# Scan states copied earlier, attention stacks loaded in the split, roots and norms reordered

## The edit

In the scan, ScalarE's copy of the first eight states comes before the first three experts' rows instead of after the next three experts' first half. The products of lot 14 are written to a buffer of their own in SX, so they don't wait for the sums of lot 13, nor do those of lot 15 wait for the sums of lot 14. Attention's q and k stacks and its va tile now belong to the layer; GpSimd fills them with their constants at the start of the split, and SyncE loads the first three stacks after the stores of batches 2, 3 and 4. The zeroing of the experts' rows in DRAM goes in two halves from a tile of half the size. TensorE makes the scores of slots 0 and 1 before the first expert's list. In both norm-and-split phases ScalarE makes the roots (Exp) two batches ahead and VectorE the norms one ahead.

```diff
+        aside = K["SX"][:, 0:2 * HP * N * N].rearrange("p (k e m v) -> p k e m v", k=N, e=2, v=N)
+        def products(n):
+            return aside if n == LOTS - 2 else prod
...
-                g.wait_ge(Y["yo"], n)
+                if n == LOTS - 2:
+                    g.wait_ge(S["laid"][0], LOTS // 2)
+                else:
+                    g.wait_ge(Y["yo"], min(n, LOTS - 2))
...
             experts_in(0)
+            copy_out(0, 0)
             experts_out(0)
...
-                copy_out(n, 0)
+                if n:
+                    copy_out(n, 0)
...
+            for b in range(BUFFERS):
+                g.memset(qs[:, b].rearrange("p h t -> p (h t)").bitcast(U32), 0).then_inc(Q["blank"], 1)
+                g.memset(ks[:, b].rearrange("p h t -> p (h t)").bitcast(U32), 0x3F803F80).then_inc(Q["blank"], 1)
+            g.memset(K["va1"][:], 1.0).then_inc(Q["ones"], 1)
...
+                if b == 2:
+                    sp.wait_ge(Q["blank"], 2 * BUFFERS)
+                    for n in range(N):
+                        sp.wait_ge(stored[n], 16)
+                if 2 <= b < 2 + BUFFERS:
+                    load_stacks(sp, Pd, 0, (b - 2) * GH, GH, qs[:, b - 2], ks[:, b - 2], Q["stacked"], 16)
+            sp.wait_ge(Q["stacked"], BUFFERS * 16 * 2 * len(RUNS))
...
-            listed(0)
             for s in range(SLOTS + 4):
                 if s < SLOTS:
                     scores(s)
+                if s == 1:
+                    listed(0)
...
+            inverse(0)
+            inverse(1)
             for t in range(B + 2):
-                if t < B:
-                    inverse(t)
+                if t + 2 < B:
+                    inverse(t + 2)
...
-            for t in range(B + 1):
-                if t < B:
-                    normed(t)
-                if t:
-                    rest(t - 1, 0)
-                    rest(t - 1, 1)
-                    values(t - 1)
+            normed(0)
+            normed(1)
+            for t in range(1, B + 1):
+                if t + 1 < B:
+                    normed(t + 1)
+                rest(t - 1, 0)
+                rest(t - 1, 1)
+                values(t - 1)
```

More of the change, by code:

```diff
@@ L518, in given_sums, with turned @@
             return run[:, n % 2, 2:2 * HP + 1:2, :, :, 1]
-        def turned(e, rows):
-            return prod[:, :, e, rows].rearrange("p k m v -> p m v k")
+        aside = K["SX"][:, 0:2 * HP * N * N].rearrange("p (k e m v) -> p k e m v", k=N, e=2, v=N)
+        def products(n):
+            return aside if n == LOTS - 2 else prod
+        def turned(n, e, rows):
+            return products(n)[:, :, e, rows].rearrange("p k m v -> p m v k")
         def by_r(n, e, rows):
@@ L589, in output @@
                 g.wait_ge(Y["hist"], 2 * n + (1 if rows == LOW else 2))
-                g.wait_ge(Y["yo"], n)
-                g.tensor_tensor(turned(e, rows), hist[:, n % 2, rows], by_r(n, e, rows), ALU.mult).then_inc(Y["out"], 1)
+                if n == LOTS - 2:
+                    g.wait_ge(S["laid"][0], LOTS // 2)
+                else:
+                    g.wait_ge(Y["yo"], min(n, LOTS - 2))
+                g.tensor_tensor(turned(n, e, rows), hist[:, n % 2, rows], by_r(n, e, rows), ALU.mult).then_inc(Y["out"], 1)
             g.wait_ge(P["idx"], 1)
@@ L626, in sums @@
                 for k in range(N):
-                    last = pe.matmul(yo.rearrange("p (e m v) -> p e m v", e=2, v=N)[:, :, rows], cst("ident"), prod[:, k, :, rows],
+                    last = pe.matmul(yo.rearrange("p (e m v) -> p e m v", e=2, v=N)[:, :, rows], cst("ident"), products(n)[:, k, :, rows],
                                      start=(k == 0), stop=(k == N - 1))
@@ L762, in _ @@
             v.wait_ge(Y["hist"], 2 * LOTS)
-            v.wait_ge(Y["yo"], LOTS - 1)
-            v.tensor_tensor(turned(1, HIGH), hist[:, (LOTS - 1) % 2, HIGH], by_r(LOTS - 1, 1, HIGH), ALU.mult).then_inc(Y["late"], 1)
+            v.wait_ge(Y["yo"], LOTS - 2)
+            v.tensor_tensor(turned(LOTS - 1, 1, HIGH), hist[:, (LOTS - 1) % 2, HIGH], by_r(LOTS - 1, 1, HIGH), ALU.mult).then_inc(Y["late"], 1)
         @block.scalar
@@ L1280 @@
 SPAN = 2 * T + 256
+BUFFERS = 3
 def split_and_choose_phase(nc, K):
@@ L1297, in split_and_choose_phase @@
         tokened = sems(nc, ctx, "s1t", "stored", 2)["stored"]
+        Q = sems(nc, ctx, "s1q", "blank ones stacked")
+        qs, ks = K["qs1"], K["ks1"]
         ps = ctx.enter_context(nc.psum_tensor("s1_ps", [128, N, T], F32))
@@ L1314, in split_and_choose_phase @@
         tok = ctx.enter_context(nc.sbuf_tensor("cz_tok", [128, 2, 2, C + E1], F32))
-        zero = ctx.enter_context(nc.sbuf_tensor("cz_zero", [128, NT // 128 * C], F32))
+        zero = ctx.enter_context(nc.sbuf_tensor("cz_zero", [128, NT // 256 * C], F32))
         at = ctx.enter_context(nc.sbuf_tensor("cz_at", [128, 3, 256], I32))
@@ L1462, in _ @@
             sp.wait_ge(P["zero"], 1)
-            sp.dma_start(Acc.rearrange("(p r) c -> p (r c)", p=128), zero[:]).then_inc(P["zeroed"], 16)
+            for half in range(2):
+                sp.dma_start(Acc.rearrange("(p n r) c -> p n (r c)", p=128, n=2)[:, half], zero[:]).then_inc(P["zeroed"], 16)
             for b in range(B):
@@ L1468, in _ @@
                         store_tokens(b, n // 2)
-            sp.wait_ge(P["zeroed"], 16)
+                if b == 2:
[5 more added lines that the diff above has]
+            sp.wait_ge(Q["stacked"], BUFFERS * 16 * 2 * len(RUNS))
+            sp.wait_ge(P["zeroed"], 32)
             sp.wait_ge(P["lists"], 16 * len(K["loads"]))
@@ L2450, in attention_and_experts_phase @@
     H, D, DV = GROUPS * GH, 16, 8
-    BUF, SB = 2 * GH, 3
+    BUF, SB = 2 * GH, BUFFERS
     SLOTS, ALL = B * H, B * GROUPS
@@ L2457, in attention_and_experts_phase @@
     with ExitStack() as ctx:
-        S = sems(nc, ctx, "ta", "ready rows score power kept3 kept1 va av out eps num rec y")
-        R = sems(nc, ctx, "tar", "blank loaded", SB)
+        S = sems(nc, ctx, "ta", "rows score power kept3 kept1 va av out eps num rec y")
+        R = sems(nc, ctx, "tar", "loaded", SB)
         placed = sems(nc, ctx, "tap", "placed", 2)["placed"]
@@ L2472, in attention_and_experts_phase @@
         y = K["XN"][:, 6 * T:8 * T].rearrange("p (b c d) -> p b c d", b=2, c=4)
-        qs = ctx.enter_context(nc.sbuf_tensor("ta_qs", [128, SB, GH, T], BF16))
-        ks = ctx.enter_context(nc.sbuf_tensor("ta_ks", [128, SB, GH, T], BF16))
+        qs, ks, va = K["qs1"], K["ks1"], K["va1"]
         rows = ctx.enter_context(nc.sbuf_tensor("ta_rows", [2, 128 + T], BF16))
-        va = ctx.enter_context(nc.sbuf_tensor("ta_va", [128, NB, H, DV, 4], F32))
         pw = ctx.enter_context(nc.sbuf_tensor("ta_pw", [128, BUF, SPAN], F32))
@@ L2499, in stacks @@
                 b = G % SB
[L2500 to L2503, removed]
+                sp.wait_ge(S["score"], GH * (G - SB) + GH)
                 load_stacks(sp, Pd, G // GROUPS, G % GROUPS * GH, GH, qs[:, b], ks[:, b], R["loaded"][b], D)
@@ L2518, in place @@
                 sp.dma_start(den[32 * g:32 * g + 32, :], osb[1:128:4, p, :]).then_inc(placed[p], 16)
-            stacks(0)
-            stacks(1)
             weights(0)
-            stacks(2)
             for G in range(ALL):
@@ L2539, in scores @@
                 b = G % SB
-                if a == 0:
-                    pe.wait_ge(R["loaded"][b], LOADS * (G // SB + 1))
+                if a == 0 and G >= SB:
+                    pe.wait_ge(R["loaded"][b], LOADS * (G // SB))
                 if s >= 2:
@@ L2683, in experts @@
                     act.activation(d, fps[:], ACT.Identity, bias=W("ffb2")[:, e:e + 1]).then_inc(U["d"], 1)
-            act.wait_ge(S["ready"], 1)
             for s in range(SLOTS):
@@ L2712, in scatter @@
                                          y[:, u % 2, c, :], None, compute_op=ALU.add).then_inc(X["added"][u], 16)
[L2714 to L2719, removed]
             for u in range(XB):
@@ L3954, in network @@
             tile(layer, "LO", [128, 2, E1, 16], F32)
+            for n in ("qs1", "ks1"):
+                tile(layer, n, [128, BUFFERS, GH, T], BF16)
+            tile(layer, "va1", [128, NB, 16, 8, 4], F32)
             split_and_choose_phase(nc, K)
```

## What the kernel has to compute

```
x  = x + s * silu(g);  xn = layernorm(x)         # every layer
# layer 0: s is a recurrence over time, 16 heads of 8x8 states; g is 48 experts on chosen tokens
S  = S * exp(w) + (S @ kk) b^T + v k^T;  y = S @ r
# layer 1: s is causal attention on a Taylor feature map; g is 8 experts, 1024 tokens each
q, k = xn @ Wq, xn @ Wk;  S, I = top_k(sigmoid(xn @ Wg).T, k)
# layers 2, 3: attention on q, k, v of the normed x, and its softmax over keys or queries
```

## The kernel as it stood

| | PE | DVE | ACT | POOL |
|---|---|---|---|---|
| busy us | 2430.5 | 2177.2 | 1700.5 | 1012.6 |
| share of the span | 80% | 72% | 56% | 33% |

### Its profile

How to read it: one execution, slowest core, us unless ns; L and a number is a source line. 1 busy time by engine, 2 the same in 40 slices (tenths; PEclk the granted TensorE clock), 3 DMA queues, 4 the chain that set the end, 5 groups by cost and what they waited for, 6 DMA issues and landing times. The chain is left out here.

```text
span 3023.2 us, 37535 instructions
## 1 busy us (share of the span) xinstructions
PE 2430.5 (80%) x10280; PEld 1063.9 (35%) x10280; DVE 2177.2 (72%) x5978; ACT 1700.5 (56%) x3085; POOL 1012.6 (33%) x979
## 2 busy tenths in 40 slices
PE   6665478885769999769999989968778888868887
PEld 2211266662334444333333333323331111224443
DVE  6999499993675665555555646668659999567776
ACT  4455244533646666441211248845569999777775
POOL 0222589971244544140000024400020000038886
PEclk8777567767879999889999989989889999989999
DMA  3112676415366665331111123300031111011110
GB/s 127 56 56 70 156 131 112 87 25 139 120 169 125 114 128 110 110 110 32 27 32 32 27 44 93 84 4 0 0 110 42 44 44 44 21 34 35 39 39 25
DMA packets 295846, 211.39 MB, mean 70 GB/s; under 512 B 155320, under 2 KB 263784, under 8 KB 295144
## 3 DMA queue, kind: packets, MB, share of 16 engines
q1 hardware_dynamic: 257696, 191.80, 24.3%
q0 software_dynamic: 19712, 14.96, 3.8%
q10 hardware_dynamic: 18256, 2.52, 0.5%
HBM read 136.18 MB, written 62.52 MB: 66 GB/s over the span
## 5 line engine op out<-in xcount | busy, mean ns | idle before, releaser
L3103 ACT ACTIVATE ca_pw<-ca_ps,ca_mx 128x512 f32<-128x512 f32 x512 | 342.5, 930 | 9.0 <-DVE ca_mx L3139 9.0
L2977 DVE CUSTOM_DVE_ANT_0 mx_sums<-mx_ps,w_w2f 128x512 f32<-128x512 f32 (+3 forms) x512 | 220.4, 486 | 155.8 <-PE mx_ps L2955 155.8
L3139 DVE TENSOR_REDUCE ca_mx<-ca_ps 128x1 f32<-128x512 f32 x512 | 311.6, 680 | 1.2 <-PE ca_ps L3069 1.2
L2934 PE MATMUL gm_ps<-gm_h,w_w2f 128*128 128x512 f32 x512 | 245.4, 612 | 0.0
L3103 ACT ACTIVATION_READ_ACCUMULATOR ca_pw<-ca_ps,ca_mx 128x1 f32 x512 | 230.8, 451 | 0.0
L3069 PE MATMUL ca_ps<-qs,ks 128*128 128x512 bf16 x512 | 175.7, 395 | 49.7 <-ACT ca_pw L3103 33.1
L2665 ACT ACTIVATE ta_pw<-ta_ps,w_cst 128x1280 f32<-128x1280 f32 x128 | 168.0, 1321 | 35.3 <-PE ta_ps L2546 35.1
L3009 ACT ACTIVATE gm_h<-gm_ps,w_w2f 128x512 f32<-128x512 f32 x64 | 44.0, 688 | 253.2 <-PE gm_ps L2934 253.2
L2384 ACT ACTIVATE at_pw<-at_ps 128x1280 f32<-128x1280 f32 x128 | 154.8, 1236 | 29.4 <-PE at_ps L2349 29.3
L2804 DVE TENSOR_TENSOR ta_pw<-ta_pw,w_cst 128x384 f32<-128x384 f32 x128 | 70.7, 553 | 134.7 <-ACT ta_pw L2665 132.9
L2711 POOL DMA_INDIRECT Acc<-XN,f_idx x64 | 104.4, 1631 | 157.3 <-DVE XN L2775 142.6
(11 more groups left out here) (575 smaller groups left out, 6291.9 us busy)
## 6 DMA issues: line engine op xcount, KB each, us to landing
Pd<-s_p SPq DMA_DIRECT2D x48, 384.0 KB, 3.1
ex_w<-e_w SPq DMA_DIRECT2D x48, 256.0 KB
Qd<-rp_q SPq DMA_DIRECT2D x4, 2048.0 KB, 9.6
ss_ellb<-Rd SPq DMA_DIRECT2D x32, 256.0 KB, 3.3
ta_qs<-Pd SPq DMA_DIRECT2D x32, 192.0 KB
ta_ks<-Pd SPq DMA_DIRECT2D x32, 192.0 KB
Pd<-cs_p SPq DMA_DIRECT2D x16, 384.0 KB, 2.5
GX<-Qd SPq DMA_DIRECT2D x44, 128.0 KB
```

The lines of the kernel that those rows point to most:

```text
L2934: last = pe.matmul(mps[:, f, :], W(("h1", "h2")[n - 2])[:, j * 512 + f * 128:j * 512 + (f + 1) * 128], src[:, j, :], start=(j == 0), stop= ...
L2977: last = v.tensor_tensor_reduce(out=sums[:, u, at:at + n], in0=ps[:, u, at:at + n], in1=K["w2f"]("down")[:, T - n:T], scale=-1.0, scalar=3 ...
L3103: act.activation(pw[:, h % BUF, jk, :], ps[:, (h * NB + jk) % BANKS, :], ACT.Exp, bias=mx[:, h % H, jk:jk + 1], accum_out=z[:, h % H, jk:j ...
L3139: v.tensor_reduce(mx[:, h % H, jk:jk + 1], ps[:, q % BANKS, :], AX.X, ALU.max, negate=True).then_inc(S["top"], 1)
```

## Measured

Change in run time: -0.35%.

The changed kernel took 3018.94 us (median of 8 runs, 3015.44 to 3021.8) where the kernel before took 3028.81 us beside it (8 runs, 3023.74 to 3031.96). The ratio is 0.9965, with a 95% interval of 0.9956 to 0.9975: by the ratio about 10.6 us less, 7.6 to 13.3, and the medians lie 9.9 us apart.

The account below looks back on a forecast made before the run. The prediction took the scan's engines to turn together at about 20.4 us a lot and VectorE to pace attention's start and layer 2's norm-and-split; 0.5 + 6.5 + 2 + 2.3 + 2 = 13.3 us gave 3013 us, range 3004 to 3020.

Parts of the forecast that it names:

- the own buffer for lot 14's products: End of the scan: GpSimd's products start near 673.7 instead of 677.85 us, VectorE's last 4.09 us wait goes; 6.5 us gained.
- The first copy: Start of the scan: most of VectorE's 9.74 us wait moves to later copies; 0.5 us gained.
- Attention's start: Attention: scores come some 7 us earlier, but the experts' lists on VectorE then set the pace; 2 us gained.
- the step that the fills and loads cost nothing: Split: it ends with VectorE's counting, so its new fills and loads cost nothing.
- The rival: Split: fills and 18 stack loads delay its stores, some 8 us each, undoing everything: about 3029 us; chance of slower 0.04.
- Layer 2's norm-and-split: Layer 2: VectorE is full at about 4.1 us a batch; bubbles at the start, 1.51 us and the next, go: 2.3 us.
- Layer 3's norm-and-split: Layer 3: half of the 4.3 us of VectorE's waits goes; 2 us gained.

## Review

### Why the sum was near although three of its steps were not

The prediction was 3013 us, 13.3 us less than the 3026.3 us first measured, and faster. Measured were 10.6 us less, and 8.2 us less when the changed kernel was run again. The direction held and so did the largest step; three smaller steps counted gains that were not there or were smaller, and a loss of some 2 us was not foreseen. That the sum came out near is partly luck.

**The main cause: the own buffer for lot 14's products.** The step said that GpSimd's products of lot 14 no longer wait for TensorE's sums of lot 13, that the last copy then stops holding VectorE, and that the last product, sum and store follow, 6.5 us earlier. With this part alone in the kernel before, the time fell by 7.9 us (ratio 0.9974, interval 0.9963 to 0.9985), beside 10.6 and 8.2 us for the whole change. In the traces GpSimd's products start at 673.80 instead of 677.85 us, the last store is issued at 690.88 instead of 697.78 us, and the next phase's first load at 701.12 instead of 708.10 us: 7.0 us. VectorE's last wait for that copy fell from 4.09 to 0.72 us:

```profile
685.61 1.03 DVE L773 TENSOR_TENSOR XN<-XN,rs_lay 128x512 f32<-128x512 f32 x1 [0.72 <-ACT XN L792]
```

The gain lies at the end of a phase with a barrier behind it, so no later work of the scan can take it back, and the time with this part alone shows that it lasts to the end of the program. GpSimd's last product now starts 0.08 us after ScalarE's copy of VectorE's last states ends, which suggests that VectorE's last step now sets the scan's end. One effect was not in the step: TensorE's sums of lot 14 took 3.72 instead of 5.24 us, with a granted clock of 1.00 from 678 to 684 us, where in the kernel before TensorE stood 4.89 us ahead of them and had 0.57 from 682 to 686 us. But TensorE's last sums wait 2.63 us for GpSimd's product, so only their own 2.51 instead of 2.84 us count: 0.3 of the 7.0 us.

**The first copy: the mechanism was right, the 0.5 us wasn't there.** The step said that VectorE's 9.74 us wait would move to later copies, since ScalarE, with the experts, turns at the same 20.4 us a lot, and that 0.5 us would be left. It moved: 7.57 us at the next copy and 2.38 us right after, 9.95 us in all. With this part alone the kernel took 3027.37 us beside 3027.75 us. Here the longest wait in a loop whose engines all turn at one pace was worth nothing by itself.

**Attention's start: 2 us, of which 1.6 us are in the trace and none is seen in the time.** The step said that scores come earlier but the experts' lists on VectorE then set the pace, so only 2 us are gained. With the stacks in the split the first output came 8.13 us earlier (906.45 instead of 914.58 us), of which 6.0 us is the phase's earlier start, so 2.1 us are the step's. But the step that the fills and loads cost nothing missed by 0.4 us: with them in the split VectorE begins attention 0.4 us later after the split's work, and 1.6 us are left (first output at 912.99 us with this part alone). With this part alone the kernel took 3027.94 us beside 3027.75 us. What hid the gain is that the rest of attention is not the same from one profile to the next. From its first instruction to the next phase's first it takes 370.5 us in the kernel before, 377.6 to 377.8 us in the three other kernels that leave attention as it was, 377.2 us with the stacks alone, and 373.0 to 373.7 us in the three profiles with the stacks and the scan's change together. Between the first output and the last 20 us of the phase, the granted clock falls to half in these never, twice, twice and once. How much of this belongs to the stacks is not shown. The rival, that the fills and the 18 stack loads hold up the split's stores, fell: with that part alone VectorE ended the split's work within 0.1 us of the old end.

**Layer 2's norm-and-split: 2.3 us predicted, 0.8 us at most, and 2 us lost behind it.** The step said that VectorE is full at 4.1 us a batch, so that each bubble removed from it shortens the phase. The failing point is that GpSimd, which multiplies behind it, was just as full. Windows of 16 us in the middle of the phase, before and then after (busy us of PE, PEld, DVE, ACT and POOL in that order):

```profile
1300.00:1316.00 16.00, 11.50 (x48) 6.92 (x48) 15.86 (x21) 13.55 (x26) 16.00 (x13) 1.00 0.53 189
```

```profile
1297.00:1313.00 16.00, 12.53 (x57) 7.73 (x57) 15.89 (x22) 13.43 (x25) 16.00 (x13) 1.00 0.53 188
```

GpSimd is busy for all 16.00 us in both. It also ends the phase: its operations of the last batches stand in a closed row in the timeline after:

```profile
1315.25 1.26 POOL L2301 TENSOR_TENSOR XN<-XN,cs_acc 128x512 f32<-128x512 f32 x1
1316.47 2.26 POOL L2296 TENSOR_TENSOR cs_p<-cs_r,cs_p 128x512 bf16<-128x512 f32 x2
1318.69 1.26 POOL L2301 TENSOR_TENSOR XN<-XN,cs_acc 128x512 f32<-128x512 f32 x1
1319.91 2.26 POOL L2296 TENSOR_TENSOR cs_p<-cs_r,cs_p 128x512 bf16<-128x512 f32 x2
1322.13 1.26 POOL L2301 TENSOR_TENSOR XN<-XN,cs_acc 128x512 f32<-128x512 f32 x1
```

From the first norm to this last product it is 33.08 us after (1322.13 - 1289.05) and 33.78 us before (1325.92 - 1292.14); with the rest of the change and the old order it was 33.37 us, and with the new order alone 32.94 us. So the order is worth 0.3 to 0.8 us here, and what VectorE saved at the start it waits for GpSimd at the end. The phase behind this one, with the same code, takes 2 us more in all three profiles with the new order (450.5 to 450.7 us) than in the five without it (448.3 to 448.5 us): the granted clock of TensorE falls once more in it. The prediction counted nothing there.

**Layer 3's norm-and-split: 2 us predicted, none found.** The step took half of VectorE's 4.3 us of waits for ScalarE as the gain. The waits are 4.3 us after the change too, and from the first root to the next phase's first load it is 34.12 us after and 34.08 us before. Preparing norms one batch ahead split the waits in smaller pieces and left their sum. The ScalarE operations that end them wait in turn for TensorE's products (the second one 1.11 us, before and after); that this is the reason is not shown.

**The sum.** 13.3 us were counted; of the steps, the traces bear out 7.0 at the scan's end, 1.6 at attention's start and 0.3 to 0.8 in layer 2, so about 9 us, and about 7 us with the 2 us lost behind layer 2's phase, beside the measured 10.6 and 8.2. The rest may lie in stretches that differ from profile to profile, such as attention. The parts do not simply add up: the order of roots and norms alone measured 3032.35 us beside 3027.75 us for the kernel before (ratio 1.0017, 1.0008 to 1.0027, 5.1 us more). The four parts alone therefore sum to 2.5 us less (-7.9 - 0.3 + 0.6 + 5.1) where the whole takes 10.6 or 8.2 us less, and the reason for that is settled only in part. In the profile with the order alone its two phases are not longer; it is late in phases whose code is as before: 2.8 us ahead of the scan, which the whole change without the order shows too, and the 2 us behind layer 2's phase, which only profiles with the order show. With the order taken out of the whole change the kernel took 3019.58 us, with it 3021.95 us beside it, a difference that the intervals do not tell from none but that agrees with these 2 us. By these profiles the order costs 1 to 2 us more than it gains.

### What to carry to other kernels

A wait at the end of a phase, ahead of a barrier, is worth its length along the chain that follows it, and a wait inside a loop whose engines all turn at one pace is worth nothing until the slowest of them turns faster. Before a bubble is counted as a gain, look for a second engine that is as full: in layer 2, GpSimd with 16.00 of 16 us stood right behind VectorE with 15.86. Where a change of a few microseconds is to be judged in a kernel of 3000, time its parts alone and read the offset between two profiles at several points of the unchanged code, since that offset moves by itself, and since a change in one phase can go along with a loss in the next: here the new order took 0.3 to 0.8 us from its phase, and the phase behind it was 2 us longer.

### What the runs showed of the hardware that was not expected

Unchanged code took different times from profile to profile, by more than most parts of this change are worth. Two places were read.

Ahead of the scan TensorE stands idle for 8.6 to 8.8 us and then resumes; the granted clock is 0.50 (1.2 GHz) when it does and comes back to 1.00 (2.4 GHz) at different moments, near 64.5 us in the kernel before and near 67.3 us in the kernel with the order of roots and norms alone, as worked out from clocks of 0.76 and 0.86 in the windows of 1 us from 64 and from 67 us. Pairs of 128x512 matmuls that took 1.07 us at full clock took 1.97 us in that stretch. Such delays came three times in the loop, 1.1, 0.9 and 0.7 us, and make up nearly all of the 2.8 us. The two rows of TensorE's timeline for the same pair, the kernel before and then the one with the new order alone:

```profile
64.90 1.07 PE L328 MATMUL rp_ps<-rp_xf,w_w 128*64 128x512 f32 x2
```

```profile
64.90 1.97 PE L328 MATMUL rp_ps<-rp_xf,w_w 128*64 128x512 f32 x2
```

The Trainium skill, page "TensorE: Matmul & The Clock Gate", Part 1, "What's actually happening", says that the moment at which the clock is released varies from run to run. The trace agrees that it varies. In the same section the Trainium skill puts the spread at 500 ns either way. Here two profiles of the same loop lie 2.8 us apart, and the measurement decides.

In the middle of layer 1's attention the second place lies. Windows of 2 us around the same work (columns as above, then clock, DMA share and GB/s), in the kernel before and after the change:

```profile
1098.00:1100.00 2.00, 1.07 (x9) 0.65 (x8) 1.44 (x4) 1.77 (x3) 1.63 (x2) 1.00 0.77 215
1100.00:1102.00 2.00, 2.00 (x5) 1.04 (x6) 1.20 (x3) 0.41 (x1) 0.00 (x0) 1.00 0.95 187
```

```profile
1092.00:1094.00 2.00, 0.00 (x0) 0.00 (x0) 0.69 (x2) 0.63 (x1) 0.35 (x1) 1.00 1.02 227
1094.00:1096.00 2.00, 1.95 (x4) 1.01 (x5) 1.36 (x4) 0.69 (x1) 0.00 (x0) 0.83 0.95 192
1096.00:1098.00 2.00, 2.00 (x3) 0.67 (x2) 0.00 (x0) 0.00 (x0) 0.00 (x0) 0.50 0.75 183
```

TensorE stopped for 2.60 us (for all of the first window) while the DMA engines were full, the clock fell to half after the stop, and the kernel lost 3.4 us against the profile of before, where TensorE's stop was 0.93 us and the clock stayed at 1.00. About 3.5 us were lost at this place in all seven profiles of changed and partly changed kernels, those with untouched attention among them; over the whole of attention, the three kernels that did not touch it took about 7 us longer than the profile of before. So that one profile is a favourable one, and the 4.7 us that attention seems to have lost after its first output in the changed kernel need not be a loss caused by the change. What makes TensorE stop there was not settled.
